# Windowed attention on 8 images: the softmax sums from one product with ones per block, over weights that VectorE has added

**Profile.** The page is one execution under the profiler, slowest core; times in us unless marked ns, Lnnn a source line. Parts: engine busy times, 40 slices in busy tenths (PEclk is TensorE's granted clock), DMA queues, the critical chain, the costliest instruction groups (busy, mean ns, idle before and its releaser), DMA issues. The chain is left out here.

```text
span 5700.9 us, 299194 instructions
## 1 busy us (share of the span) xinstructions
PE 4932.4 (87%) x125629; PEld 3455.2 (61%) x125629; DVE 3491.4 (61%) x6214; ACT 2448.1 (43%) x5048; POOL 2342.4 (41%) x2822
## 2 busy tenths in 40 slices
PE   3898888988888888888888888898888888988887
PEld 1666656666666666666666666666666665666665
DVE  3566656666566665666656665566656665556665
ACT  1444444444444444444444444444444444444443
POOL 4334334444334343444334444434343434334443
PEclk8999999999999999999999999999999999999999
DMA  6556455555556554555555555555555555555555
GB/s 210 151 167 171 141 153 165 168 160 157 153 153 174 157 163 141 172 162 169 152 149 168 172 151 162 154 163 169 154 164 146 169 160 151 154 158 169 171 149 148
DMA packets 438447, 915.17 MB, mean 161 GB/s; under 512 B 72538, under 2 KB 282402, under 8 KB 436802
## 3 DMA queue, kind: packets, MB, share of 16 engines
q1 hardware_dynamic: 336610, 587.43, 36.0%
q0 software_dynamic: 100448, 307.89, 17.6%
HBM read 573.87 MB, written 321.20 MB: 157 GB/s over the span
## 5 line engine op out<-in xcount | busy, mean ns | idle before, releaser
L860 ACT ACTIVATE prob<-stb 128x512 f32<-128x512 f32 (+1 forms) x2496 | 1277.5, 562 | 1943.9 <-PE stb L700 1941.4
L1012 DVE TENSOR_REDUCE nm<-mxb 128x2 f32<-128x448 f32 x2324 | 1355.8, 616 | 448.9 <-PE mxb L679 446.9
L531 POOL TENSOR_TENSOR ostage<-osc,ostage 128x256 f32<-128x256 f32 x576 | 419.2, 729 | 2334.6 <-DVE osc L1024 2332.3
L718 PE MATMUL pvb<-prob,ones 128*32 128x64 f32 (+1 forms) x27648 | 1073.7, 239 | 102.5 <-issue 102.3
L718 PE MATMUL pvb<-prob,vt 128*32 128x64 f32 (+1 forms) x27648 | 1097.7, 243 | 70.9 <-issue 60.0
L1020 DVE RECIPROCAL rr<-pvb 128x256 f32<-128x256 f32 x576 | 1005.7, 1746 | 49.8 <-DVEq L994 19.4
L679 PE MATMUL mxb<-ks,qs 128*64 128x256 f16 x9296 | 785.5, 280 | 220.5 <-DVE nm L1012 177.6
L700 PE MATMUL stb<-qs,ks 128*64 128x128 f16 (+1 forms) x19968 | 786.7, 221 | 116.0 <-issue 115.9
L718 PEld LDWEIGHTS pvb<-prob,vt 128*32 128x32 f32 x27648 | 687.2, 112 | 287.9 <-issue 237.3
L700 PEld LDWEIGHTS stb<-qs,ks 128*64 128x64 f16 x19968 | 580.6, 111 | 396.0 <-issue 373.0
L718 PEld LDWEIGHTS pvb<-prob,ones 128*32 128x32 f32 x27648 | 740.5, 111 | 109.5 <-issue 108.6
(11 more groups left out here) (62 smaller groups left out, 4474.1 us busy)
## 6 DMA issues: line engine op xcount, KB each, us to landing
ks<-k_mem SPq DMA_DIRECT2D x588, 208.0 KB, 4.0
qs<-q_mem SPq DMA_DIRECT2D x582, 192.0 KB, 4.8
k_mem<-knat SPq DMA_DIRECT2D x196, 416.0 KB
ostage<-in_x POOLq DMA_DIRECT2D x392, 192.0 KB
q_mem<-qnat SPq DMA_DIRECT2D x196, 384.0 KB, 2.7
b_mem<-qnat SPq DMA_DIRECT2D x194, 384.0 KB, 4.3
schunk<-in_x POOLq DMA_DIRECT2D x384, 192.0 KB
out_x<-ostage POOLq DMA_DIRECT2D x384, 192.0 KB, 2.8
```

What stands on the lines that cost most here:

```text
L531: nc.gpsimd.tensor_tensor(here, osc[:, w % 2], here, ALU.add).then_inc(res_done, 1)
L718: mm = nc.tensor.matmul(o, v, prob[:, g, h].rearrange("p r q -> p (r q)")[:, c0:c0 + n], start=(blk == m and m % 2 == 0 and g == 0 and kin ...
L860: nc.scalar.activation(prob[:, g, :, r0:r0 + n, :], stb[g][:].rearrange("p (h r q) -> p h r q", h=GH, r=2)[:, :, r0:r0 + n, :], ACT.Exp).t ...
L1012: nc.vector.tensor_reduce(nm[:, m // 6, 2 * g:2 * g + 2, m % 6], windows, axis=AX.XY, op=ALU.max, negate=True).then_inc(max_done, 1)
```

**Timings so far.**

| | before |
|---|---|
| time, median of three runs | 5713.83 us |
| time of the profiled execution | 5702.48 us |
| its span, first to last instruction | 5700.9 us |
| mean granted TensorE clock | 0.973 |
| TensorE matmul busy | 4932.4 us, 87%, 125629 records |
| VectorE busy | 3491.4 us, 61%, 6214 instructions |
| ScalarE busy | 2448.1 us, 43% |
| GpSimd busy | 2342.4 us, 41% |
| DMA, mean | 161 GB/s |

**Reference program.**

```python
def _softmax(x, axis=-1):
    return jax.nn.softmax(x, axis=axis)
...
        attn = jnp.einsum('bnqd,bnkd->bnqk', q, k) * SCALE
        attn = attn + pos_embed_rel(q, height_rel, width_rel)
        attn = jax.nn.softmax(attn, axis=-1)
        out = jnp.einsum('bnqk,bnkd->bnqd', attn, v)
```

**Change tried.**

`prob` gets two buffers, by the step's parity. `weigh` multiplies by the values only. When both tiles of a block have their weights, VectorE adds the two (`add`) into `psum`, and TensorE multiplies that sum by ones, once for each block (`total`), right after the scores two steps on. `expo` now waits until the sum that read its buffer is done, and `window` waits for `total` in place of `weigh`. For the room, `xraw` has one buffer of rows of x in place of two, so rows are loaded one row of blocks ahead and no longer two, and the first statistics use five buffers in place of six.

```diff
-NSTAT = 6
+NSTAT = 5
...
-        prob = sb("prob", [P, GROUPS, GH, 2, NQ], F32)
-        xraw = sb("xraw", [P, 2, HALVES, ROWPX], F32)
+        prob = sb("prob", [P, 2, GROUPS, GH, 2, NQ], F32)
+        psum = sb("psum", [P, GROUPS, GH, NQ], F32)
+        xraw = sb("xraw", [P, HALVES, ROWPX], F32)
...
-                    u, far = t + 3, t + 5
+                    u, far = t + 3, t + 4
...
-                    for kind in range(2):
-                        for h in range(GH):
-                            col = 256 * kind + P * g + NQ * (blk % 2)
-                            o = pvb[blk // 2 % 2][DH * h:DH * h + DH, col:col + n]
-                            v = vt[:, m, DH * (GH * g + h):DH * (GH * g + h) + DH] if kind == 0 else ones[:]
-                            mm = nc.tensor.matmul(o, v, prob[:, g, h].rearrange("p r q -> p (r q)")[:, c0:c0 + n],
-                                                  start=(blk == m and m % 2 == 0 and g == 0 and kind == 0),
-                                                  stop=False, skip_group_check=True)
-                mm.then_inc(pv_done, 1)
+                    for h in range(GH):
+                        col = P * g + NQ * (blk % 2)
+                        nc.tensor.matmul(pvb[blk // 2 % 2][DH * h:DH * h + DH, col:col + n],
+                                         vt[:, m, DH * (GH * g + h):DH * (GH * g + h) + DH],
+                                         prob[:, (t + m) % 2, g, h].rearrange("p r q -> p (r q)")[:, c0:c0 + n],
+                                         start=(blk == m and m % 2 == 0 and g == 0), stop=False, skip_group_check=True)
+
+            def total(blk, number):
+
+                pe.wait_ge(summed, number + (HEAD + 1))
+                for g in range(GROUPS):
+                    for h in range(GH):
+                        col = 256 + P * g + NQ * (blk % 2)
+                        mm = nc.tensor.matmul(pvb[blk // 2 % 2][DH * h:DH * h + DH, col:col + NQ], ones[:],
+                                              psum[:, g, h, :], start=False, stop=False, skip_group_check=True)
+                mm.then_inc(ones_done, 1)
...
                         scores(t, s)
+                        if s >= 2:
+                            total(s - 2, a0 + (NB * t + s - 2))
...
+                    total(NB - 1, a0 + (NB * t + NB - 1))
...
-            def expo(m, g, number):
+            def expo(t, m, g, number, sums):
+                if g == 0:
+                    act.wait_ge(summed, sums)
+                    act.sem_inc(passed_act, 1)
                 act.wait_ge(st_done, number + 2)
...
-                            expo(s, g, s0 + (STEPS * t + 2 * s + g))
+                            expo(t, s, g, s0 + (STEPS * t + 2 * s + g), a0 + (NB * t + max(s - 1, 0) + HEAD))
...
+            def add(t, blk, number, done):
+                dve.wait_ge(ones_done, number + HEAD)
+                dve.sem_inc(passed_dve, 1)
+                dve.wait_ge(exp_done, done)
+                nc.vector.tensor_tensor(psum[:].rearrange("p g h q -> p (g h) q"),
+                                        prob[:, (t + blk) % 2, :, :, 1, :].rearrange("p g h q -> p (g h) q"),
+                                        prob[:, (t + blk + 1) % 2, :, :, 0, :].rearrange("p g h q -> p (g h) q"),
+                                        ALU.add).then_inc(summed, 1)
...
                             maxima((t + ahead) % NB, unit, m0 + (24 * t + 24 * ahead + unit))
+                        if s:
+                            add(t, s - 1, a0 + (NB * t + s - 1), s0 + (STEPS * t + 2 * s + 2 + HEAD))
```

More of the change, by code:

```diff
@@ L174, in build @@
         rraw = vt[0:96].rearrange("p m c -> p (m c)")[:, 3 * HALVES * CH:3 * HALVES * CH + 4 * BLOCK * DH]
-        rtmp = prob[0:96].rearrange("p g h r q -> p (g h r q)")[:, 0:4 * BLOCK * DH]
+        rtmp = prob[0:96].rearrange("p a g h r q -> p (a g h r q)")[:, 0:4 * BLOCK * DH]
         qflat = qs[:].rearrange("p a h c -> p (a h c)").bitcast(F32)
         ROWS8 = HALVES * ROWPX
-        chunk = [xraw[:, k] for k in range(2)]
+        chunk = [xraw[:]]
         chunk += [qflat[:, ROWS8 * k:ROWS8 * k + ROWS8].rearrange("p (h c) -> p h c", h=HALVES)
-                  for k in range(NSTAT - 2)]
+                  for k in range(NSTAT - 1)]
         q_mem = nc.dram_tensor("q_mem", (GROUPS, P, 2, NB * NQ), F16).ap()
@@ L232, in build @@
         exp_done = sem("exp_done")
-        pv_done = sem("pv_done")
+        summed = sem("summed")
+        ones_done = sem("ones_done")
+        passed_act = sem("passed_act")
         mx_done = sem("mx_done")
@@ L426, in load_seg @@
             def load_seg(b, u):
-                dst, done = xraw[:, u % 2], x_in[u % 2]
+                dst, done = xraw, x_in[u % 2]
                 def rows(at_row, row, n):
@@ L450, in normalise @@
                 r0, rows = (HALO, HALO) if u == EDGE else (0, BLOCK)
-                raw = xedge if u == EDGE else xraw[:, u % 2]
+                raw = xedge if u == EDGE else xraw
                 padded = xn[:, 0:rows, :].rearrange("p r (m c) -> p r m c", c=BLOCK)
@@ L480, in _ @@
             load_seg(0, 0)
-            load_seg(0, 1)
             load_stage(0, 0)
@@ L486, in _ @@
             normalise(EDGE)
[L487 to L495, removed]
+            for u in range(3):
+                pool.wait_ge(x_in[u % 2], (u // 2 + 1) * XIN)
+                normalise(u)
+                load_seg(0, u + 1)
             with pool.Fori(0, IMGS) as b:
@@ L549, in _ @@
             pool.wait_ge(stage_in, XIN * (IMGS * NB + 2))
-            pool.wait_ge(x_in[0], XIN * (IMGS * NB // 2 + 3))
+            pool.wait_ge(x_in[0], XIN * (IMGS * NB // 2 + 2))
             pool.wait_ge(x_in[1], XIN * (IMGS * NB // 2 + 2))
@@ L555, in _ @@
             pe.sem_inc(st_done, 1)
+            pe.sem_inc(ones_done, HEAD)
             pe.wait_ge(const_in, N_CONST)
@@ L743, in _ @@
                 w0 = pe.snap(b * (NB * WINDOWS))
+                a0 = pe.snap(b * (NB * NB))
                 x0 = pe.snap(b * (NB + 1))
@@ L859, in expo @@
                 r0, n = halves[0][0], len(halves)
-                nc.scalar.activation(prob[:, g, :, r0:r0 + n, :],
+                nc.scalar.activation(prob[:, (t + m) % 2, g, :, r0:r0 + n, :],
                                      stb[g][:].rearrange("p (h r q) -> p h r q", h=GH, r=2)[:, :, r0:r0 + n, :],
@@ L873, in _ @@
                 s0 = act.snap(b * (NB * STEPS))
+                a0 = act.snap(b * (NB * NB))
                 n0 = act.snap(b * (32 * NB))
@@ L896, in _ @@
             dve.sem_inc(win_done, HEAD)
+            dve.sem_inc(summed, HEAD)
             dve.wait_ge(w_in, 64)
@@ L1017, in window @@
                 dve.sem_inc(passed_dve, 1)
-                dve.wait_ge(pv_done, done)
+                dve.wait_ge(ones_done, done)
                 bank = pvb[w % 2]
@@ L1044, in _ @@
                 s0 = dve.snap(b * (NB * STEPS))
+                a0 = dve.snap(b * (NB * NB))
                 m0 = dve.snap(b * (NB * 2 * NB))
@@ L1073, in _ @@
                             w = (s - 3) // 2
-                            window(w, w0 + (WINDOWS * t + w), s0 + (STEPS * t + 2 * s), d0 + (WINDOWS * t + w))
+                            window(w, w0 + (WINDOWS * t + w), a0 + (NB * t + 2 * w + 2 + HEAD), d0 + (WINDOWS * t + w))
                     w = WINDOWS - 1
-                    window(w, w0 + (WINDOWS * t + w), s0 + (STEPS * t + STEPS), d0 + (WINDOWS * t + w))
+                    window(w, w0 + (WINDOWS * t + w), a0 + (NB * t + 2 * w + 2 + HEAD), d0 + (WINDOWS * t + w))
 def kernel(x, L0_conv_q_weight, L0_conv_kv_weight, L0_conv_height_rel, L0_conv_width_rel):
```

**Outcome.** New time over old: 1.0687, so slower.

The change made the kernel slower: 6109.35 us (median of 4 runs, 6103.79 to 6120.81) against 5719.27 us for the kernel before on the same chip, a ratio of 1.0687 with a 95% interval of 1.0669 to 1.0706. The profiled execution has a span of 6107.5 us, 406.6 us longer than the one of before.

A forecast was written before the change was run, and what follows sets the result against it. The prediction took TensorE, busy for 87% of the span, to set the time: 5714 - 300 (product with ones) + 60 (burst starts) + 100 (wait for the sum) = 5574, so 5575 us, range 5430 to 5740.

The forecast's parts named there:

- TensorE's wait for the sum: At TensorE's total: VectorE's sum stands behind the late maximum, holding back total and next exponential; 0.1 us a block, 100 us.
- The forecast's case for a slower kernel: VectorE becomes the limit in seven steps with maxima, each waiting 0.6 us; row loses 4.2, saves 3.1; 5840 us; slower 0.20.
- the 60 us for starts: TensorE's total as its own burst between scores and maxima: 1152 starts at an estimated 0.05 us cost about 60 us.
- 0.53 us a step for the product with ones: Half of TensorE's weighing burst; saving 0.26 us of it a step gives 3.1 us a row, about 300 us.
- the 0.27 plus 0.05 us: TensorE's kept product of 64 columns for each block, 0.27 us, and the estimated cost of starting its burst, 0.05 us.
- The price of the sums: On VectorE: 1152 sums of 128x512 at 0.65 us each, 750 us in all.
- single buffer for x: Loading of x rows: the one buffer is refilled a whole row ahead and costs nothing.
- A free share of 39%: VectorE is free 39% of the span, but with the maxima busy 5.29 of 6 us.

**Why the prediction was wrong.**

**The main cause.** The changed kernel lost 390 us because VectorE's sum stands last in VectorE's list for a step. Ahead of it stand corrections of projections, which wait until ScalarE has read what TensorE computed in that same step, and in six of the thirteen steps the reduction of a late maximum (the last of the window maxima that VectorE takes in a step). TensorE asks for the sum right after the next scores and so waited 761 us for it, 0.81 us at each of 940 places. With the sum moved ahead of the step's projections, same work and same operands, that wait was 114 us and the kernel took 5658 us in place of 6109 us: 451 us hang on the place of one instruction. With VectorE's list left alone and TensorE's product moved to a later place, just ahead of the weighing, it took 5785 us.

**The step that failed.** The prediction put TensorE's wait for the sum at 0.1 us a block, 100 us in all; it was 761 us. It read from the lists that the sum stands "behind the late maximum", gave VectorE's full time in the steps with maxima as the reason, and did not follow in time what the items ahead of the sum wait for. In the trace it is the projection that holds the sum up: ScalarE has read it at 3013.61, then come two corrections, the reduction (3014.70 to 3015.31) and the sum (to 3015.91), while TensorE has only a weighing of 0.57 us and scores of about 1 us to cover that. VectorE's last idle time before the sum was ended by such a read for 838 of 1152 sums, and 462 of the 761 us fell on blocks whose sum has no late maximum ahead of it. The forecast's case for a slower kernel, 0.6 us of wait in seven steps and 5840 us, named the wait for the sum but took VectorE's lack of time as its cause. VectorE was busy for 4.2 to 4.8 of 6 us in such steps, and the wait came at 940 of 1152 blocks. The sum of that case comes to 5820 us (5714 and 96 rows at 1.1 us), or to about 5880 with the 60 us for starts, not to 5840, and only six of the seven steps have a late maximum.

**The gain.** The prediction counted 0.53 us a step for the product with ones and half of it as saved, 300 us. Without any product with ones the kernel before is only 212 us faster, and would be 337 us faster at most at an equal granted clock (0.949 in that run, 0.973 before); half of it could not bring 300. Read from one start to the next, weighing fell by 0.44 us and a total costs 0.36 us, not the 0.27 plus 0.05 us that were assumed: 0.08 us in each of 1152 blocks is 92 us, an estimate from the timelines, and the kernel with the sum in its better place gained 72 us. The two are near, but that kernel has other costs too, 114 us of wait for the sum among them. The burst had been read with its last matmul's tail, which the next burst overlaps (1.09 against 1.03 us), and halved; but a weighing by the values alone takes 0.57 us, more than half of it. The Trainium skill, "Perfetto Trace Analysis", section "Identifying the Most-Contended Engine", says that matmul busy time is not a good measure of how close a kernel is to its peak, because pipelined instructions look smaller in the trace. Here it is no measure of what a removal brings either: without the product it fell by 350 us and the time by 212, while TensorE's idle time rose by 165 us. Whether the page's reason has a part in that, no run shows.

**VectorE's work.** The price of the sums was right in kind: 0.65 us was predicted, the median was 0.68 and the mean 0.74 us, 850 us in all against 750; VectorE's busy time grew by 749 us, since a sum overlaps its neighbours. "VectorE has no time for it" is not the cause: the faster kernel has 891 us of sums. At the late place the work itself does cost something, since unused sums there made the kernel before about 150 us slower, together with the single buffer for x.

**The single buffer for x.** It was said to cost nothing. In the faster kernel it is there and the time is below that of before, so it cannot explain the loss; a small share was not measured apart.

**What hid part of the loss.** TensorE's idle time at its own issue fell from 425 us to 73 us in the changed kernel. With 761 us of new wait the span so grew by only 407 us. When most of the wait was taken away by moving the sum, 263 us of idle time at issue were there again. What TensorE lacks in that time was not tried and stays open.

**What to carry to other kernels.**

When work moves to another engine, follow one operand in time: what stands ahead of it in that engine's list, what those items wait for, and when the reader asks. A free share of 39% says nothing about whether a result is ready; here a place in the list, without any change of work, was worth 451 us. And read what a burst of matmuls is worth from the start of one burst to the start of the next, or better by leaving it out once: 212 us against some 600 us, to which 0.53 us a step add up for the whole product.

**What the runs showed of the hardware.**

A sum takes 669 ns at least and 681 ns in the median, but 2181 ns at most (min/median/max in the row):

```profile
L1034 DVE TENSOR_TENSOR psum<-prob x1152: 669/681/2181, 151.5 to 6086.9; 128x512 f32<-128x512 f32 x192
```

The long ones fall on GpSimd's work. In the trace of the changed kernel 673 sums ran while GpSimd had no instruction in work, and none of them took more than 693 ns; all 129 that took more than 750 ns overlap a GpSimd instruction that computes. Another 125 overlap such an instruction too and were not lengthened. One of the long ones, in the timeline:

```profile
3061.57 1.76 POOL L467 TENSOR_TENSOR xs<-xn,xs 128x832 f16<-128x832 f32 x1
3061.95 1.92 DVE L1034 TENSOR_TENSOR psum<-prob 128x512 f32<-128x512 f32 x1
...
3063.93 0.43 PE L725 MATMUL pvb<-psum,ones 128*32 128x64 f32 x16 [1.82 <-DVE psum L1034]
```

GpSimd's subtraction ends at 3063.33, and the sum, started 0.38 us after it, ends 0.54 us later still, at 3063.87; TensorE paid 1.82 us for this one. The Trainium skill, "SBUF — State Buffer", section "SBUF: two separate sides", has a VectorE operation with two SBUF inputs and a GpSimd operation that reads SBUF block each other for a whole instruction. The trace fits that for the long sums, with 1.92 us for this one against a median of 0.68; why the 125 others were spared stays open, and no run took GpSimd's work away to show the cause.
